# Other units for VectorE's jobs and their products in a fused attention and mixture kernel

### Which function is being tuned?

```python
def block(x):                                  # x: 1 x 2048 x 128, float32
    q, k, v = split(layernorm(x) @ w_qkv)      # 16 heads of 8
    q, k = rope(q), rope(k)
    p = softmax(where(causal, q @ k.T * 8 ** -0.5, min))
    x = x + (p @ v) @ w_out
    n = layernorm(x)
    gate = softmax(n @ router_W.T + router_b)  # 6 routes, the best 2 kept and scaled to sum 1
    low = n @ routed_A.T                       # 6 routes of rank 16
    return x + (n @ base_W.T + base_b) + (n @ shared_A.T) @ shared_B.T + sum_e(gate_e * low_e @ routed_B_e.T)
```

### What does the change do?

Places of jobs are changed in the stretches that begin at units 8, 24, 76, 160 and 216; the order of the jobs among themselves stays. `SMALL_PLACES` has the same numbers.

```diff
 PLACES = (
     (0, 0, 2, 2, 2),
-    (0, 1, 1, 3, 6, 6, 7, 11, 15, 15),
-    (6, 9, 10, 11, 12, 18, 22, 23, 25, 30, 34, 37, 40),
-    (3, 3, 5, 8, 11, 19, 26, 31, 34, 34, 35, 39, 40, 44, 46, 50, 50, 51, 54, 61, 61, 62, 68, 72),
-    (7, 8, 10, 10, 12, 17, 19, 24, 27, 27, 33, 37, 40),
-    (3, 6, 9, 11, 15, 18, 21, 24, 27, 33, 33, 34, 38, 41, 43, 46, 46, 50, 53, 56),
+    (0, 0, 0, 3, 6, 6, 7, 10, 12, 12),
+    (3, 8, 9, 11, 12, 18, 19, 19, 22, 29, 32, 35, 39),
+    (0, 0, 5, 8, 11, 19, 26, 30, 34, 34, 35, 38, 38, 42, 44, 48, 52, 52, 54, 57, 57, 57, 67, 72),
+    (8, 8, 11, 11, 14, 17, 19, 26, 27, 27, 33, 36, 39),
+    (0, 3, 9, 11, 15, 18, 21, 25, 27, 33, 37, 37, 42, 42, 43, 45, 45, 50, 54, 56),
 )
```

More of the change, by code:

```diff
@@ L231 @@
 )
[L232 to L235, removed]
+SMALL_PLACES = ((1, 2, 5), (3, 3, 3, 13))
 ACT_PLACES = (10,)
```

### Where does the old version spend its time?

The page is one execution under the profiler, slowest core; times in us unless marked ns, Lnnn a source line. Parts: engine busy times, 40 slices in busy tenths (PEclk is TensorE's granted clock), DMA queues, the critical chain, the costliest instruction groups (busy, mean ns, idle before and its releaser), DMA issues.

```text
span 294.4 us, 7507 instructions
## 1 busy us (share of the span) xinstructions
PE 277.8 (94%) x2995; PEld 104.0 (35%) x2995; DVE 139.4 (47%) x420; ACT 270.2 (92%) x310; POOL 64.8 (22%) x138
## 2 busy tenths in 40 slices
PE   7978988999999999999999999999999999999996
PEld 2844332212222222132233124445433435434444
DVE  6876957686051558516171036522113262326055
ACT  8778899899999999999998999999999998999921
POOL 3546465423403021040030121010101010103002
PEclk9999999999999999999999999999999999999999
DMA  6343443004610000000000700001000000000000
GB/s 199 108 118 98 128 117 104 0 3 108 175 41 2 4 0 2 0 0 2 2 0 24 211 20 2 2 2 38 0 3 2 2 3 19 18 2 2 21 0 18
DMA packets 15400, 11.81 MB, mean 40 GB/s; under 512 B 2097, under 2 KB 14370, under 8 KB 15362
## 3 DMA queue, kind: packets, MB, share of 16 engines
q1 hardware_dynamic: 14738, 10.71, 13.2%
q0 software_dynamic: 192, 0.39, 0.5%
q10 hardware_dynamic: 432, 0.20, 0.3%
HBM read 3.95 MB, written 1.05 MB: 17 GB/s over the span
## 4 chain that ended last, share of the span: by engine, by line
PE 51%; ACT 26%; issue 14%; DVE 7%; ACTq 0%; DVEq 0%
ACT pbuf L773 25%; PE po L1251 23%; PE ps L1225 14%; PE ps L1379 3%; PE pm L1267 1%; PE pm L1261 1%; PE pm L1313 1%; PE pm L1273 1%; PE pm L1319 1%; PE pm L1327 1%; PE ps L1267 1%; DVE rest L866 1%; DVE rot L873 1%; DVE xn L491 1%; PE pm L1323 1%
## 5 line engine op out<-in xcount | busy, mean ns | idle before, releaser
L773 ACT ACTIVATE pbuf<-ps 128x1024 f32<-128x1024 f32 (+1 forms) x280 | 253.5, 1074 | 7.0 <-PE ps L1225 6.0
L1251 PE MATMUL po<-pbuf,va 128*9 128x256 f32 (+3 forms) x1792 | 143.8, 426 | 1.3 <-DVE oq L846 1.0
L1225 PE MATMUL ps<-qst,kst 64*128 64x256 bf16 (+3 forms) x888 | 97.0, 298 | 7.8 <-ACT pbuf L773 3.7
L691 POOL TENSOR_SCALAR_AFFINE_SELECT pbuf<-pbuf 128x256 f32<-128x256 f32 (+1 forms) x104 | 47.7, 481 | 193.6 <-ACT pbuf L773 192.9
L1225 PEld LDWEIGHTS ps<-qst,kst 64*128 64x128 bf16 x888 | 30.2, 94 | 106.2 <-ACT pbuf L773 79.7
L1251 PEld LDWEIGHTS po<-pbuf,va 128*9 128x9 f32 x1792 | 35.2, 89 | 55.4 <-issue 33.6
L846 DVE STREAM_TRANSPOSE oq<-po 128x256 f32<-128x256 f32 (+1 forms) x24 | 12.9, 538 | 63.6 <-PE po L1251 63.3
L866 DVE TENSOR_TENSOR rest<-pm,sinT 32x512 f32<-32x512 f32 x16 | 11.0, 687 | 0.3
L1014 DVE TENSOR_TENSOR xs<-pm,xs 128x512 f32<-128x512 f32 (+1 forms) x4 | 2.5, 624 | 12.7 <-PE pm L1327 12.7
L813 DVE BATCH_NORM_STATS2 stats<-xs 128x6 f32<-128x128 f32 x32 | 7.1, 281 | 2.5 <-DMA xs<-x_dram 1.4
L1267 PE MATMUL ps<-xnT,wqkv 128*128 128x256 f32 (+1 forms) x24 | 7.9, 458 | 0.3 <-ACT xnT L722 0.3
(11 more groups left out here) (163 smaller groups left out, 198.4 us busy)
## 6 DMA issues: line engine op xcount, KB each, us to landing
qst<-parts SPq DMA_DIRECT2D x18, 128.0 KB, 2.7
kst<-parts SPq DMA_DIRECT2D x18, 128.0 KB, 2.5
xs<-x_dram SPq DMA_DIRECT2D x4, 256.0 KB, 3.5
cosT<-rope_c_dram SPq DMA_DIRECT2D x3, 256.0 KB, 4.0
sinT<-rope_s_dram SPq DMA_DIRECT2D x3, 256.0 KB, 4.2
out_dram<-xs SPq DMA_DIRECT2D x3, 256.0 KB, 2.3
kst<-parts SPq DMA_DIRECT2D x8, 64.0 KB, 2.2
qst<-parts SPq DMA_DIRECT2D x7, 64.0 KB, 2.4
```

Source lines behind the costliest of these rows:

```text
L691: ins = nc.gpsimd.affine_select(out=edge, in_=edge, compare_op=ALU.is_ge, fill=0.0, base=0, pattern=[[0, edge.shape[1]], [1, P]], channel_ ...
L773: nc.scalar.activation(probs[:, :, 0:width], ps[:, SLOT[u], :, 0:width], ACT.Exp, scale=SCALE).then_inc(exp_ready, 1)
L1225: ins = nc.tensor.matmul(ps[:, SLOT[u], e, place:place + n], side(kst, e)[:, g * 2 + pair, key:key + P], side(qst, e)[:, g * 2 + pair, q:q ...
L1251: ins = nc.tensor.matmul(po[32 * j:32 * j + DH + 1, output(i, g, q0, n)], va[:, kt, g * GH + j, :], pbuf[:, u % NPB, at:at + n], start=blk ...
```

### How long did it take before?

| | us |
|---|---|
| time, median of 3 (lowest to highest) | 296.04 (295.94 to 296.11) |
| profiled execution, span | 294.4 |
| TensorE busy | 277.8 (94%) |
| ScalarE busy | 270.2 (92%) |
| its exponentials (L773), busy, and idle before them | 253.5, 7.0 |
| the same, 80 to 100 us, busy | 19.88 of 20 |
| VectorE busy | 139.4 (47%) |
| GpSimd busy | 64.8 (22%) |

### What was expected?

From 62 us on ScalarE's exponentials set the pace, TensorE close behind. A 2.8 us stall, less 0.8 given back and 0.1 to 0.2 for ScalarE, left 1.9 us lost; later moves centred on 0: 297.9 us, range 297.0 to 298.8.

### Did it help?

New time over old: 1.008, so slower.

| | before | changed |
|---|---|---|
| time, us, median of 6 (lowest to highest) | 295.97 (295.94 to 296.11) | 298.40 (296.29 to 300.52) |
| ratio, 95% interval | | 1.008 (1.0051 to 1.0108) |
| the profiled execution, its own time | | 296.29 |
| its span | 294.4 | 294.5 |
| ScalarE idle before its exponentials, us | 7.0 | 7.3 |

The changed kernel is 2.4 us slower, and its times scatter over 4 us where those of before scatter over 0.2 us. The granted clock is that of TensorE; 1.0 is full speed. The profiled execution is the fastest of the six. The six have mean granted clocks of 1.0 (this one), 0.994 (four, 297.91 to 298.76 us) and 0.989 (one, 300.52 us).

The account below looks back on a forecast made before the run.

Parts of the forecast that it names:

- the ten moves of the stretch at unit 8: VectorE's in-order queue: a new place matters only where a job passes an evacuation or its product moves; these change nothing.
- L1 passes the critical evacuation: Stretch at unit 24: L1, moved from unit 30 to 27, now precedes the evacuation of unit 28, moving it past 45.42.
- The rows land at 47.1: L1's rows land 4.5 us after issue at 42.53; the values product of 46.08 starts about 48.9, a 2.8 us stall.
- Given back: TensorE's wait of 0.78 us before transpose T at 51.90 disappears, as T's rows are ready at 53.5, before TensorE arrives.
- Less a short wait of TensorE for ScalarE: After the early stall: 0.1 to 0.2 us taken off the loss of 2.0 us, leaving 1.9 us.
- An early delay is not won back: An early TensorE delay that empties the score buffers, at most three ahead, stays in the total time.
- The later moves: O two units earlier, R four, U one nearer to F, last O four later: -0.6 to +0.6 us, centre 0.

Follow-up runs that it names:

- filler products: The changed kernel with 8 products of 512 columns, results unread, ahead of TensorE's wait for the evacuation of unit 28: 296.72 us, ratio 1.0025.

### Why was the prediction right, partly by luck in its size?

The main cause of the measured slowdown is one moved job. L1, the layer norm of the third chunk of rows, went ahead of the evacuation of unit 28 in VectorE's in-order queue while its input rows were still in flight. The evacuation waited behind it, TensorE's next values product waited for the evacuation (1.83 us in the profile, none before), and ScalarE ran out of scores. In five of the first six executions, and three of eight in a later set, the mean granted clock was also low; in the one of them that was profiled, and in one with L1 alone moved, it had fallen to half for about 3.4 us right behind the wait. With this L1 alone put back and every other move kept the kernel took 295.78 us against 296.09 before (ratio 0.9987), and with L1 kept ahead but its rows loaded earlier 295.09 us (0.9955). Both are faster than before, so the loss needs the two together, the place and the late rows. The prediction was 297.9 us and the measurement 298.40 (296.29 to 300.52). Direction and mechanism of the wait were forecast; that the size agrees is partly luck, as four terms of the sum were off.

- **Only moves that pass an evacuation or move a product matter; the ten moves of the stretch at unit 8 change nothing.** Five of its ten places change, not ten. That they change nothing the trace bears out: from 14 to 42 us VectorE has the same 48 rows in the same order in both. They come 0.3 us earlier, but that lead is there before the first moved job, at 14 us.
- **L1 passes the critical evacuation and holds it up.** Right: the evacuation went from 45.42 to 47.07, and TensorE waited.
- **The rows land at 47.1, TensorE stalls for 2.8 us.** Mis-sized in four of the five profiles in which L1 waited. The 4.5 us that the transfer took in the one trace of before was taken as fixed. In the profiles in which L1 waited for the transfer it took 3.0, 3.0, 3.1, 3.4 and 4.4 us, and the stall was 1.83 us at 3.0. Where it took 4.4, with filler products in the wait, the values started at 48.84, as the forecast's 48.9 has it. The Trainium skill, "DMA: Bandwidth & Descriptors", section "Latency and other measured facts", says that the access latency of HBM, the largest part of a transfer's fixed cost, grows under load; the spread from 3.0 to 4.5 us of one 256 KB load is seen here, a test of its cause was not made.
- **Given back: the 0.8 us that TensorE had waited for the transpose T.** Right in kind, but not all of it: 0.78 became 0.19 us in the profile, and 0.28 with rows that took 4.4 us.
- **Less a short wait of TensorE for ScalarE, 0.1 to 0.2 us.** Mis-sized: it was about 0.6. Before, the first and third values products stood 3.67 us apart (46.08 and 49.75), with TensorE waiting for ScalarE between them (0.23 us of it named in the trace); behind the stall the same two stood 3.03 us apart. With rows that took 4.4 us the values started 2.85 us late against ScalarE, and 2.85 - 0.50 - 0.64 = 1.71 us is what ScalarE lost from unit 25 to 44, against the 1.9 forecast. With rows that took 3.0 us it lost 0.69 us.
- **An early delay is not won back.** Right: the profile with the longest lag at unit 44 among those at full clock, 1.71 us, ended 297.53 us, 1.5 above before, and the gain of the later moves accounts for nearly all of the rest.
- **The later moves: -0.6 to +0.6 us, centre 0.** They gained 0.3 us; the gap of 0.31 us that ScalarE had behind the product of O is closed in the trace. One move was misread: in the stretch at unit 76 U goes from place 68 to 67 while F stays at 72, so U moves away from F, not nearer.
- **What the sum lacked: the clock.** The forecast had no term for it. In the later profile of the changed kernel, of 298.03 us, the granted clock behind the wait was 0.50, that is 1.2 instead of 2.4 GHz, from about 49 to 52.5 us, and a values product of 1.05 us took 1.89. TensorE had been idle from about 46 to 48.1 us. The fall cost about 1.3 us in each of two traces, by what ScalarE lost beyond the wait's own part. Five of the first six executions had a mean clock of 0.994 or less, three of eight in a later set. The Trainium skill, "TensorE: Matmul & The Clock Gate", Part 1, says that the gate has these two levels and follows how busy TensorE has been of late; the windows of 0.50 right behind the idle stretch agree.

So the total came out near the forecast by errors of opposite sign: the rows landed earlier than assumed (about 1.2 us of loss less, where they took 3.0 us), and the clock's fall put as much on top. The changed kernel's profile at clock 0.994 adds up: 296.05 before, 2.26 us lost by unit 44, less the 0.3 gained later, gives 298.0 us, and it took 298.03. The five executions of the first set with a lower clock were not profiled, and that their loss splits the same way is not shown. In the second set, with fewer low clocks, the changed kernel took 297.13 us (ratio 1.0032), the lower part of the range. Why the share of executions with a fall differs between sets is open.

### What carries over to other kernels?

In an in-order queue, ask of every move what it passes: a job that waits for a transfer must not stand ahead of one that another engine waits for, unless its data have certainly landed. The time that one trace gives for a transfer is one sample; size the wait by its spread. And where TensorE has hardly an idle moment, price a wait like these (1.7 to 2.1 us) twice, once as the wait and once as the possible fall of its clock behind it (here another 1.3 us).

### What did the runs show of the hardware?

- In two traces the granted clock fell to 0.50 right behind a single gap in otherwise dense work, and nowhere else in them. Among these waits the length does not tell whether it falls: it stayed at 1.0 behind 1.83 and 1.84 us and fell behind 1.68 and 2.12 us.
- The fall came at once in one trace (the first group of values products behind the wait took 1.74 us) and one group later in the other (1.05 us, then 1.89 for the next values group). It lasted 3.4 us in both.
- The same 256 KB load, issued at 42.1 to 43.0 us, took between 3.0 and 4.5 us to land, in seven traces.
